# A hybrid attention, feed-forward and state-space block: scan states written to SBUF, one PSUM pair of factors, and the PSUM banks shared out anew

## The edit

The scan writes its states to SBUF, over dBu, and the product reads them there. The factors always lie in banks 0 and 1, every scan and product is one instruction over 1,024 elements, and ScalarE makes both factors of unit K + 1 after the scan of unit K. The bank that comes free goes to the side programme, which has five: scores take three in turn, gate and up have two each, and in the feed-forward all turning and the down projection use the fifth, the turning of h now in two parts with a copy after each. The second direction's convolution has its own place in SBUF, so its taps come at visit 13 and not at 22, and the preparation has 32 visits and not 38, over the same number of units.

```diff
-YB = 3
-SB = (4, 5, 6, 7)
+YB = 2
+SB = (3, 4, 5, 6, 7)
...
-MERGE_N, FFN_N, LAT_N, ATT_N, PREP_N = 18, 53, 26, NS + 3, 38
+MERGE_N, FFN_N, LAT_N, ATT_N, PREP_N = 18, 53, 26, NS + 3, 32
...
-        xc = area(DT, T)
+        xc = [area(DT, T), arena[:, at_xT + CK * T:W].rearrange("p (a b) -> p a b", b=T)]
...
@@ VectorE: feed-forward
-                        if d == 7:
+                        if d == 5:
                             v.wait_ge(E.sem, E.at("up", b, f, t))
                             v.wait_ge(A.sem, A.at("silu", b, f, t))
                             v.tensor_tensor(hh.rearrange("p (a b) -> p a b", b=FH),
                                             sg.rearrange("p (a b) -> p a b", b=FH),
-                                            psum[:, SB[0]:SB[1] + 1, 0:FH], ALU.mult).then_inc(V.sem, V.mark("h", b, f, t))
-                        if d == 8:
+                                            psum[:, SB[2]:SB[3] + 1, 0:FH], ALU.mult).then_inc(V.sem, V.mark("h", b, f, t))
...
@@ VectorE: scan
                     back = g % NP >= DT
-                    lo, hi = unit_banks(K)
-                    if hi == lo + 1:
-                        a2 = psum[:, lo:hi + 1].rearrange("p e t -> p (e t)")
-                        b2 = dBu[K % SLOTS].rearrange("p e t -> p (e t)")
-                        if back:
-                            a2, b2 = a2[:, ::-1], b2[:, ::-1]
-                        v.tensor_tensor_scan(a2, a2, b2, 0.0, ALU.mult, ALU.add).then_inc(V.sem, V.mark("scan", K))
-                    else:
-                        for e, bank in enumerate((lo, hi)):
-                            a2, b2 = psum[:, bank], dBu[K % SLOTS][:, e]
-                            if back:
-                                a2, b2 = a2[:, ::-1], b2[:, ::-1]
-                            v.tensor_tensor_scan(a2, a2, b2, 0.0, ALU.mult, ALU.add
-                                                 ).then_inc(V.sem, V.mark("scan", K))
+                    factors = psum[:, 0:2].rearrange("p e t -> p (e t)")
+                    states = dBu[K % SLOTS].rearrange("p e t -> p (e t)")
+                    if back:
+                        factors, states = factors[:, ::-1], states[:, ::-1]
+                    v.tensor_tensor_scan(states, factors, states, 0.0, ALU.mult, ALU.add).then_inc(V.sem, V.mark("scan", K))
                     advance(side, visits[2 * k])
                     v.wait_ge(V.sem, V.at("scan", K))
-                    if hi == lo + 1:
-                        v.tensor_tensor(dBu[K % SLOTS], psum[:, lo:hi + 1], bc[K % BCS][:, 1], ALU.mult
-                                        ).then_inc(V.sem, V.mark("hc", K))
-                    else:
-                        for e, bank in enumerate((lo, hi)):
-                            v.tensor_tensor(dBu[K % SLOTS][:, e], psum[:, bank], bc[K % BCS][:, 1, e], ALU.mult
-                                            ).then_inc(V.sem, V.mark("hc", K))
+                    v.tensor_tensor(dBu[K % SLOTS], dBu[K % SLOTS], bc[K % BCS][:, 1], ALU.mult
+                                    ).then_inc(V.sem, V.mark("hc", K))
...
@@ VectorE: second convolution
-                    for s, first in ((0, 11), (1, 24)):
+                    for s, first in ((0, 11), (1, 17)):
...
@@ ScalarE: feed-forward
-                        if d == 3:
+                        if d == 2:
...
-                        if d == 15:
-                            a.wait_ge(E.sem, E.at("hqT", b, f, t))
+                        if d == 13:
+                            a.wait_ge(E.sem, E.at("hqT", b, f, t, 0))
                             if t >= 2:
                                 a.wait_ge(E.sem, E.at("down", b, f, t - 2))
-                            copy(hqT[:, t % 2, 0:4], psum[:, SB[2]].rearrange("p (a b) -> p a b", b=P))
-                            copy(hqT[:, t % 2, 4], psum[:, SB[3], 0:P])
-                            copy(hqT[0:FR, t % 2, 5], psum[0:FR, SB[3], P:2 * P], "hqT_sb", b, f, t)
+                            copy(hqT[:, t % 2, 0:4], psum[:, SB[4]].rearrange("p (a b) -> p a b", b=P), "hqT_sb", b, f, t, 0)
+                        if d == 15:
+                            a.wait_ge(E.sem, E.at("hqT", b, f, t, 1))
+                            copy(hqT[:, t % 2, 4], psum[:, SB[4], 0:P])
+                            copy(hqT[0:FR, t % 2, 5], psum[0:FR, SB[4], P:2 * P], "hqT_sb", b, f, t, 1)
...
@@ ScalarE: preparation
-                    if 22 <= i < 22 + DT:
-                        if i == 22:
-                            a.wait_ge(s_kept_xc[0], 16 * (n + 1))
-                        tap(1, i - 22)
+                    if 13 <= i < 13 + DT:
+                        if i == 13:
+                            a.wait_ge(G.sem, G.at("residual", n))
+                        tap(1, i - 13)
...
@@ ScalarE: factors
-            def early(K):
-                if K % NQ == 0:
+            def factors(K, e):
+
+                b, p, q, s, m = unit(K)
+                if q == 0 and e == 0:
                     a.wait_ge(G.sem, G.at("edge", K // NQ))
-                if K >= 2:
-                    a.wait_ge(V.sem, V.at("hc", K - 2))
-                b, p, q, s, m = unit(K)
-                e = first_free(K)
-                nc.scalar.activation(psum[:, unit_banks(K)[e]], dt[:, (K // NQ) % 2], ACT.Exp,
-                                     scale=neg_a[:, s, m, 2 * q + e:2 * q + e + 1]).then_inc(A.sem, A.mark("dA", K, 0))
-
-            def late(K):
-                if K >= 1:
-                    a.wait_ge(V.sem, V.at("hc", K - 1))
-                b, p, q, s, m = unit(K)
-                e = 1 - first_free(K)
-                nc.scalar.activation(psum[:, unit_banks(K)[e]], dt[:, (K // NQ) % 2], ACT.Exp,
-                                     scale=neg_a[:, s, m, 2 * q + e:2 * q + e + 1]).then_inc(A.sem, A.mark("dA", K, 1))
+                if K >= 1 and e == 0:
+                    a.wait_ge(V.sem, V.at("scan", K - 1))
+                nc.scalar.activation(psum[:, e], dt[:, (K // NQ) % 2], ACT.Exp,
+                                     scale=neg_a[:, s, m, 2 * q + e:2 * q + e + 1]).then_inc(A.sem, A.mark("dA", K, e))
...
-                        early(K + 1)
+                        factors(K + 1, 0)
                     advance(side, visits[2 * k])
                     if K + 1 < NK:
-                        late(K + 1)
+                        factors(K + 1, 1)
...
@@ TensorE: feed-forward
-                        if d in (0, 5):
+                        if d in (0, 2):
                             if d == 0:
                                 pe.wait_ge(A.sem, A.at("xqT_sb", b, f, t // 2))
                                 if t >= 1:
-                                    pe.wait_ge(V.sem, V.at("h", b, f, t - 1))
-                            else:
-                                pe.wait_ge(A.sem, A.at("silu", b, f, t))
+                                    pe.wait_ge(A.sem, A.at("silu", b, f, t - 1))
+                            elif t >= 1:
+                                pe.wait_ge(V.sem, V.at("h", b, f, t - 1))
                             for c in range(2):
                                 at = (c if d == 0 else 2 + c) * FH
-                                accumulate(psum[:, SB[c], 0:FH],
+                                accumulate(psum[:, SB[c if d == 0 else 2 + c], 0:FH],
                                            [(xT[:, k, t * P:t * P + P], w_gu[:, k, at:at + FH]) for k in range(CK)],
                                            *(("gate" if d == 0 else "up", b, f, t) if c == 1 else ()))
-                        if d == 14:
-                            pe.wait_ge(G.sem, G.at("hq", b, f, t))
-                            if t == 0:
-                                pe.wait_ge(A.sem, A.at("xqT_sb", b, f, 1))
+                        if d in (12, 14):
+                            half = (d - 12) // 2
+                            if d == 12:
+                                pe.wait_ge(G.sem, G.at("hq", b, f, t))
+                                if t == 0:
+                                    pe.wait_ge(A.sem, A.at("xqT_sb", b, f, 1))
+                                else:
+                                    pe.wait_ge(V.sem, V.at("ffn_out", b, f, t - 1))
                             else:
-                                pe.wait_ge(V.sem, V.at("ffn_out", b, f, t - 1))
-                            for c in range(FT):
+                                pe.wait_ge(A.sem, A.at("hqT_sb", b, f, t, 0))
+                            for c in (range(4), range(4, FT))[half]:
                                 M = P if c < FT - 1 else FR
-                                turn(psum[0:M, SB[2 + c // 4], (c % 4) * P:(c % 4) * P + P], hq[:, t % 2, c * P:c * P + M],
-                                     *(("hqT", b, f, t) if c == FT - 1 else ()))
+                                turn(psum[0:M, SB[4], (c % 4) * P:(c % 4) * P + P], hq[:, t % 2, c * P:c * P + M],
```

(49 more changed lines are left out.)

13 lines of the change are left out of this document (5 added, 8 removed).

## The program it belongs to

```python
# x: (8, 512, 256) f32; every layer reads a layer-normalised x
x = x + latent_attention(norm(x))    # 16 heads, causal, latent size 32, rotary
x = x + ffn(norm(x))                 # fp4 grid in blocks of 16: down(silu(gate) * up), 256 -> 704 -> 256
x = x + mamba(norm(x))
x = x + ffn(norm(x))

def mamba(r):
    xs, z = split(layernorm(r, gamma, beta) @ in_w)
    for each direction (forward, backward):
        xc = silu(depthwise_conv4(xs) + b)
        dt, Bm, Cm = split(xc @ xproj_w)        # 64, 16, 16
        dt = softplus(dt @ dt_w + dt_b)
        h_t = exp(dt * A) * h_(t-1) + dt * Bm * xc    # 512 channels x 16 states
        y_t = sum_n h_t * Cm + xc * D
    return r + (concat(y_fwd, y_back) @ merge_w * silu(z)) @ out_w
```

## The kernel as it stood

| what | before |
|---|---|
| time, median of three runs | 4946.05 us |
| profiled execution, its time / its span | 4945.22 us / 4943.3 us |
| TensorE busy, share | 3769.8 us, 76% |
| VectorE busy | 3207.9 us, 65% |
| ScalarE busy | 1954.8 us, 40% |
| GpSimd busy | 1928.2 us, 39% |
| mean granted TensorE clock | 0.896 |
| dBu on GpSimd, one | 2370 ns x512 |
| merge, 2125 to 2150 us: TensorE / VectorE busy | 25.00 / 13.33 us |
| second feed-forward, 2225 to 2250 us | 18.97 / 17.14 us |
| attention, 2350 to 2375 us | 20.43 / 15.52 us |
| preparation, 2050 to 2075 us | 17.90 / 17.74 us |

### One profiled run, no edit

The page is one execution under the profiler, slowest core; times in us unless marked ns, Lnnn a source line. Parts: engine busy times, 40 slices in busy tenths (PEclk is TensorE's granted clock), DMA queues, the critical chain, the costliest instruction groups (busy, mean ns, idle before and its releaser), DMA issues.

```text
span 4943.3 us, 39901 instructions
## 1 busy us (share of the span) xinstructions
PE 3769.8 (76%) x13522; PEld 1960.2 (40%) x13522; DVE 3207.9 (65%) x3874; ACT 1954.8 (40%) x3692; POOL 1928.2 (39%) x1122
## 2 busy tenths in 40 slices
PE   5865877778777887678877787777877788767657
PEld 5542433344433444234432444433433345323213
DVE  2244666776667766666677666767666766666784
ACT  0434543335433354434534244333543335443331
POOL 0213533535334443345334354343533444334561
PEclk9987998889888998899988899888998889989888
DMA  3004443633435343443336244263343534344670
GB/s 72 1 5 152 133 129 122 224 96 134 136 120 185 117 129 114 159 153 130 127 102 215 91 140 137 94 213 96 134 136 120 185 113 132 115 156 152 202 252 30
DMA packets 195610, 649.49 MB, mean 131 GB/s; under 512 B 26061, under 2 KB 37328, under 8 KB 189264
## 3 DMA queue, kind: packets, MB, share of 16 engines
q1 hardware_dynamic: 195408, 646.95, 40.4%
HBM read 595.52 MB, written 51.38 MB: 131 GB/s over the span
## 4 chain that ended last, share of the span: by engine, by line
PE 46%; DVE 29%; ACT 9%; issue 7%; POOL 5%; DMA 3%; SPq 1%; ACTq 0%; POOLq 0%; DVEq 0%
PE banks L1258 20%; PE banks L1498 9%; DVE banks L850 7%; PE banks L1435 5%; PE banks L1287 4%; PE banks L1263 4%; DVE sb_arena L861 4%; DVE banks L856 4%; ACT sb_arena L1022 3%; POOL sb_arena L985 3%; PE banks L1411 3%; DVE sb_arena L865 2%; ACT banks L1223 2%; DMA sb_arena<-rows_bc 2%; DVE sb_arena L777 2%
## 5 line engine op out<-in xcount | busy, mean ns | idle before, releaser
L985 POOL TENSOR_TENSOR sb_arena<-sb_arena 128x1024 f32<-128x1024 f32 x512 | 1213.4, 2370 | 2308.0 <-PE banks L1498 1350.9
L1498 PE MATMUL banks<-sb_arena,sb_ident 128*128 128x512 f32 x2048 | 1143.6, 687 | 449.7 <-DVE sb_arena L861 208.8
L1223 ACT ACTIVATE banks<-sb_arena,sb_neg_a 128x512 f32<-128x512 f32 x512 | 353.2, 690 | 1644.3 <-DVE sb_arena L861 1082.3
L850 DVE TENSOR_TENSOR_SCAN banks<-banks,sb_arena 128x1024 f32<-128x1024 f32 x341 | 781.4, 2291 | 156.6 <-ACT banks L1223 121.8
L1498 PEld LDWEIGHTS banks<-sb_arena,sb_ident 128*128 128x128 f32 x2048 | 410.1, 214 | 988.3 <-issue 371.4
L1022 ACT ACTIVATE sb_arena<-banks 128x512 f32<-128x512 f32 (+4 forms) x752 | 375.0, 519 | 909.2 <-PE banks L1263 658.5
L1263 PE MATMUL banks<-sb_ident,sb_arena 128*128 128x128 f32 (+1 forms) x2082 | 348.3, 297 | 415.2 <-POOL sb_arena L899 157.0
L1263 PEld LDWEIGHTS banks<-sb_ident,sb_arena 128*128 128x128 f32 (+1 forms) x2082 | 251.8, 150 | 625.7 <-ACT sb_arena L1022 194.5
L722 DVE TENSOR_REDUCE sb_nmax<-banks 128x1 f32<-128x512 f32 (+3 forms) x352 | 224.6, 638 | 386.1 <-PE banks L1438 386.0
L856 DVE TENSOR_TENSOR_SCAN banks<-banks,sb_arena 128x512 f32<-128x512 f32 x342 | 399.9, 1215 | 67.7 <-ACT banks L1223 63.3
L861 DVE TENSOR_TENSOR sb_arena<-banks,sb_arena 128x1024 f32<-128x1024 f32 x341 | 415.1, 1217 | 3.8
(11 more groups left out here) (130 smaller groups left out, 4621.5 us busy)
## 6 DMA issues: line engine op xcount, KB each, us to landing
sb_arena<-rows_bc SPq DMA_DIRECT2D x512, 1024.0 KB, 5.5
kept_xc<-sb_arena SPq DMA_DIRECT2D x16, 1024.0 KB, 7.8
kept_z<-sb_arena SPq DMA_DIRECT2D x16, 1024.0 KB, 4.5
sb_arena<-kept_z SPq DMA_DIRECT2D x64, 256.0 KB, 6.0
sb_arena<-kept_xc SPq DMA_DIRECT2D x64, 256.0 KB, 5.9
kept_zs<-sb_arena SPq DMA_DIRECT2D x8, 1024.0 KB, 8.9
sb_arena<-kept_zs SPq DMA_DIRECT2D x8, 1024.0 KB, 11.1
sb_xin<-in_x SPq DMA_DIRECT2D x8, 512.0 KB, 8.2
```

The source lines that it names most:

```text
L850: v.tensor_tensor_scan(a2, a2, b2, 0.0, ALU.mult, ALU.add).then_inc(V.sem, V.mark("scan", K))
L985: nc.gpsimd.tensor_tensor(dBu[K % SLOTS], u[:, p % 2].unsqueeze(1).to_broadcast([P, 2, T]), bc[K % BCS][:, 0], ALU.mult).then_inc(G.sem, G ...
L1223: nc.scalar.activation(psum[:, unit_banks(K)[e]], dt[:, (K // NQ) % 2], ACT.Exp, scale=neg_a[:, s, m, 2 * q + e:2 * q + e + 1]).then_inc(A ...
L1498: mm = pe.matmul(psum[:, YB], ident[:, :], dBu[K % SLOTS][:, e], start=(q == 0 and e == 0), stop=(q == NQ - 1 and e == 1))
```

## Forecast, written ahead of the run

One loop of 512 scan units, TensorE most used (76%), but engines waiting for each other in attention, feed-forward and preparation, where the change acts. -12 - 48 - 75 + 40 + 30 = -65 us gave 4,880 us, range 4,790 to 4,990.

## Measured

The changed kernel takes 4742.68 us (median of four runs, 4734.11 to 4758.17); the kernel before takes 4949.26 us beside it. The profiled execution took 4758.17 us with a span of 4756.3 us.

A forecast was written before the change was run, and what follows sets the result against it.

The forecast's parts named there:

- The step that failed: the feed-forward: Feed-forward: separate gate and up banks attack 46 us of TensorE waiting, half taken; a second turn-and-copy per tile costs 30 us.
- second turn-and-copy: Feed-forward: a second round trip per tile, guessed at 0.5 us on 64 tiles, 30 us lost.
- The third score bank: Attention: attacks 51 us of TensorE waiting for exponentials; half taken, within 48 us gained together with separate gate and up banks.
- The second convolution: Preparation: it no longer waits for the first to be stored; 75 us gained of 161 us VectorE waits for taps.
- The scan's part: Scan loop on VectorE: 12 us gained from whole scans and products, 40 us lost to products reading two SBUF operands.
- whole instructions: VectorE: half scans and half products become whole on 171 units, saving 49 us, a quarter of it, 12 us, gained.
- products that read two operands in SBUF: VectorE beside GpSimd: 0.3 us more per product, about 155 us, a quarter of it, 40 us, on the path.
- The other side: Slower case: ScalarE stops for each scan, products collide with GpSimd's; 0.3 us per unit on the path, about 5,030 us; slower 0.20.

## Review

### Why the prediction was right in its direction and wrong in its size

The forecast was 4,880 us, from 4,790 to 4,990, as a sum of five terms. Faster was right; the kernel took 4742.68 us against 4949.26, ratio 0.9583 (0.9551 to 0.9615). The main cause is one that the forecast did not name: in the feed-forward, the place of the chain through h (silu(gate) * up), and with it of GpSimd's scaling of h, against the borders of the scan's units. Moving the old feed-forward by two visits against the units, and nothing else, gave back 107 of the 124 us that the old feed-forward costs.

- **The step that failed: the feed-forward.** The forecast read it through the banks: half of the 46 us that TensorE waited for silu would be gained, and 30 us lost to a second turn-and-copy. Together it gave the feed-forward almost nothing. Putting the feed-forward of before back into the changed kernel cost 124 us (4866.49 us), over half of the whole gain. The banks as such are the small part of it: the same old feed-forward, sharing its banks and waiting for silu, but with its visits moved by two against the units, took 4759.85 us; and the new one with its banks kept but with everything from h on two visits later took 4896.12 us. Before, GpSimd's scaling of h stood right behind a dBu that had to wait for TensorE's state sum: data ready at 2216.81 us, dBu from 2217.80, scaling from 2220.12, TensorE's turning at 2221.56. After, the scaling stands ahead of both and starts 0.08 us after its data. Of the 64 scalings 32 were late in this way before, 36 with the old feed-forward in the changed kernel, 56 with the chain from h on two visits later, and none after or with the old feed-forward moved. The mean delays were 1.67, 1.91, 3.86 and twice 0.08 us: in the run moved by two they sum to 117 us less, and the kernel took 107 us less; in the run two visits later they sum to 242 us more, and it took 153 us more. Two waits of the profile before pointed to it: TensorE's 157 us for that scaling, and GpSimd's 1,351 us for the state sum, which looked harmless because GpSimd was 39% busy. They fell to 106 and 748 us; with the old feed-forward in the changed kernel they were 188 and 1,087 us, so nearly half of the fall of the second comes with the other parts of the change. The runs move every step of the stage, or the whole chain from h on, and never the scaling alone. That the place and not the banks decides is what the runs show; that the scaling is the link is read from the delays, the waits and the timeline.
- **TensorE's clock is a part that the forecast left out.** With the old feed-forward unmoved, a stage had 4.0 us more of TensorE busy time beside 3.9 us more of idle time than with it moved by two visits, for the same matmuls, at a mean granted clock of 0.83 against 0.86. Both are shares of full speed, mixed of time at the two levels of 2.4 and 1.2 GHz. By the ratio of the clocks about 2.5 of the 4.0 us are an effect of it (an estimate). From the kernel before to the changed one, busy time fell by 2.8 of the 8.0 us that a stage became shorter, while the mean granted clock hardly moved (0.845 against 0.853), so of the gain itself the clock is a small part.
- **The third score bank: mechanism right, size halved wrongly.** Of the 51 us that TensorE waited for the exponentials, half was counted. With two score banks in the changed kernel the time was 4800.63 us, 58 us more, and the wait came back with 58.3 us. So all of the wait was on the path. The attention stage is 83% to 86% TensorE (144.6 of 173.6 us busy before, 142.2 of 166.2 after), which fits that.
- **The second convolution: right mechanism, taken twice too large.** 75 us were counted from 161 us of VectorE's waiting for taps. With the old preparation the changed kernel took 4777.44 us, 35 us more, while that wait was 161.6 and not 54.0 us. That run also has the 38 visits of before. So a third of the wait counted; what filled the rest was not followed.
- **The scan's part: net small, the cost larger than thought.** The forecast had 12 us gained from whole instructions and 40 us lost to products that read two operands in SBUF, 28 us of loss net. The kernel before with only this part took 4961.89 us against 4952.64, ratio 1.0009 (0.9992 to 1.0026), no measurable change. The product's mean was 1,675 ns in that kernel and 1,734 in the changed one, 0.46 and 0.52 us over the 1,217 of before and not the assumed 0.3. In the kernel with only this part, the products took 223 us more (858 against 634). VectorE got part of it back itself: the scans took 15 us less and the convolution 34 us less (153 against 187), so that its busy time rose by 168 us. That this cost so little means that something else paid it back or that it was off the path; the earlier making of the factors is the candidate, and it was not tried apart.
- **The other side, ScalarE stopping for each scan,** did appear as a wait: 1,956 us for scans where it had been 1,644 for products. It did not make the kernel slower: with the scan's part alone the same wait was 1,893 us, and the time did not change measurably. The 5,030 us given for this case do not follow from its terms either: 0.3 us on 512 units are 154 us, so with all gains lost the time would be 5,100 us, and 5,025 only if the 75 us of the convolution are kept.

What remains for the separate banks and the turning in two parts together, the moved old feed-forward against the new one, is 4759.85 against 4742.68 us, or ratios of 0.9597 (0.9578 to 0.9616) against 0.9583 (0.9551 to 0.9615): too little to be told from nothing. The banks have a share in the cause all the same: with gate and up apart, up need not wait for silu, and that is what let the chain of h start two visits sooner. Moving the visits was the other way to the same place.

### What to carry to other kernels

When side work is woven into a loop on engines that run in order, look at which instruction stands in front of each link of the side chain at the loop's borders: here two visits of shift, with no change to work, buffers or waits, were worth 107 of 4,866 us. A long wait on an engine that is 39% busy is harmless only if nothing behind it in its queue is awaited. Here a wait of TensorE in a stage where it was over 80% busy counted in full, and a wait of VectorE in a mixed stage for a third.

### What the runs showed of the hardware

Most VectorE products that read both operands from SBUF and began while GpSimd was in an instruction of its own took longer, by up to 2.2 us. By the starts in the trace of the kernel after, 275 of the 512 products began while a GpSimd product was running, and their mean was 2,178 ns; the other 237 had 1,218 ns. Before, with one operand in PSUM, none of the 341 whole products took over 1,226 ns, and the 184 of them that began while a GpSimd product was running had a mean of 1,218 ns. One case, from the timeline of the kernel after:

```profile
1605.05 2.35 POOL L963 TENSOR_TENSOR sb_arena<-sb_arena 128x1024 f32<-128x1024 f32 x1 [0.46 <-DMA sb_arena<-rows_bc]
...
1605.36 3.12 DVE L843 TENSOR_TENSOR sb_arena<-sb_arena 128x1024 f32<-128x1024 f32 x1
...
1607.36 2.25 POOL L938 TENSOR_TENSOR sb_arena<-sb_arena 128x512 f32<-128x512 f32 x1
...
1609.56 1.26 POOL L939 TENSOR_TENSOR sb_arena<-sb_arena 128x512 f32<-128x512 f32 x1
```

The product ends at 1608.48, 1.1 us after dBu's end at 1607.40: about its own length, as if it had begun in earnest when dBu was done; and the next GpSimd addition of 512 elements took 2.25 us, where the one after it took 1.26. The Trainium skill says this in SBUF — State Buffer, section "Who interferes with whom": a VectorE instruction with two SBUF inputs and a GpSimd instruction that reads SBUF exclude each other, and the later one blocks until the first is done. The trace agrees, with 3.12 us against 1.22. The same section says that a VectorE instruction with at most one SBUF input, outside the two-port modes, does not contend with GpSimd; the 1,226 ns that no product from PSUM exceeded agrees too.
